# One pass of a graph kernel, share_sums, with its group loops written out on SyncE, DVE and PE

## The chip, the cores and the metric

The kernel runs on one core of one Trainium2 chip. The metric is the device time of one execution in microseconds. Before the change the median of 3 runs is 5484.96 us.

## What is computed

Four graph layers over the same graph: 3125 nodes with 128 features, 100000 edges sorted by their target node. The change lies in the last step of the first layer, the sum of projected messages:

```python
proj = jnp.einsum('nd,rdo->nro', x, W_r)
msg = proj[src, edge_type] * attn_mean[:, None]
out = jax.ops.segment_sum(msg, dst, num_segments=n_nodes) + bias
```

`attn_mean` is a softmax weight of each edge, a mean over four rules. The other three layers (two plain propagations and a transformer convolution) and the norms between them are not touched.

## The kernel before

Nodes stand in 25 tiles of 128 (`NT`). Edges are packed into steps of 128 edges that all point into one node tile; 4 steps (`GS`) are a group, and there are 808 steps in 202 groups (`net.GROUPS`). `NG` is 4: four slots of buffers, so a group n uses slot (n - 1) % 4. An edge's row in a step is a partition.

`relation_scores` gathers, for each edge, a 1 KB row from the fused table, uses its first half for the score, and SyncE writes the second half (the projected row) to the DRAM tensor `second_halves` (`p_rows`). Then the softmax shares are computed (`relation_shares`), and `share_sums` (line 2154) reads the projected rows back and sums them by target node. Three engines work in it:

- SyncE (`load`, line 2171) waits until a slot is free (semaphore `summed`), then issues one DMA of 256 KB, the group's projected rows, into `rows` (`V`, line 2173), counted on one semaphore per slot (`loaded[g]`).
- DVE (`body`, line 2182) waits for the same `summed`, then makes four one-hot matrices 128 x 128 (`share_onehot`, `OH`, line 2185): a column is hot where it is the edge's place in the node tile, and it holds the edge's share. The last one raises `weighed`.
- PE (`body`, line 2204) reads the node tile numbers of the group's four steps from SBUF into registers (`StepTiles.at`: the load is line 1548, the bound on the registers line 1549), waits for `weighed` and `loaded[g]`, and issues four matmuls (line 2209) that add one-hot transposed times rows to the node tile's place in PSUM (`tile_sums`, seven banks, all 25 tiles). The place is chosen by a register. In fp32 each matmul shows in the trace as two weight loads and two matmuls, 8 of each in a group. The last raises `summed`.

`summed` starts at 4, so SyncE and DVE may be four groups ahead of PE.

Before the pass PE sets the PSUM banks to zero with 14 records of matmuls (line 2202), after it PE closes them (line 2215), and DVE copies them out (line 2193).

All three engines go through the groups with `each_group` (line 1525): a hardware loop over passes of four groups, with the number of the pass in a register, 50 passes here, and the last two groups behind it with constants:

```python
    looped = min(iters or net.ITERS, net.GROUPS // NG)
    with eng.Fori(0, looped) as i:
        iteration(i)
    for i in range(looped, net.ITERS):
        iteration(i)
```

Inside the loop, a column of `dloc` and `share`, a row of `p_rows`, and the target value of a semaphore depend on that register, so they are worked out on the engine's own sequencer while it runs. Line 1533 is the loop's head and its end. The other large passes of the kernel, the gathers of `relation_scores` and of the convolution, are written out already, except for SyncE's `spill`.

Of the kernel before, what the change touches and what calls it, by code (L numbers as in the profile page):

```python
# [25 lines left out]
ALU = mybir.AluOpType  # L26
# [3 lines left out]
P = 128  # L30
# [3 lines left out]
GS = 4  # L34
NG = 4
# [5 lines left out]
def ceil_div(a, b):  # L41
    return -(-a // b)
# [1476 lines left out]
def groups_in(net, i):  # L1519


    return min(NG, net.GROUPS - i * NG) if isinstance(i, int) else NG


def each_group(net, eng, body, iters=None):


    def iteration(i):
        for g in range(groups_in(net, i)):
            body(i, g, i * NG + (g + 1), i * IT + g * GS)  # L1530
# [6 lines that stand above are left out]
# [617 lines left out]
def share_sums(net, p_rows):  # L2154

    nc, NT = net.nc, net.NT
    BANKS = ceil_div(NT, 4)
    with ExitStack() as sc:
        OH = net.sb(sc, "share_onehot", [P, NG, GS, P])
        V = net.sb(sc, "rows", [P, NG, GS, D])  # L2160
        zero = net.sb(sc, "zero_row", [P, 512])
        pS = net.ps(sc, "tile_sums", [P, BANKS, 4, P])
        place = pS[:, :, :, :].rearrange("p b e q -> p (b e) q")
        net.loops += 1
        sem = net.loop_sem
        loaded = [sem(f"rows_loaded{g}") for g in range(NG)]
        weighed, summed = sem("onehot_weighed"), sem("summed")
        with nc.Block() as block:
            @block.sync
            def _(sp):  # L2170
                def load(i, g, n, col):
                    sp.wait_ge(summed.sem, summed.after(n))
                    sp.dma_start(V[:, g, :, :], p_rows[bass.ds((i * NG + g) * P, P), :].rearrange(
                        "p (e d) -> p e d", d=D)).then_inc(loaded[g].sem, 16)

                each_group(net, sp, load)

            @block.vector
            def _(dve):
                dve.memset(zero[:, :], 0.0).then_inc(net.dve_done.sem, 1)  # L2180

                def body(i, g, n, col):
                    dve.wait_ge(summed.sem, summed.after(n))
                    for e in range(GS):
                        ins = dve.tensor_scalar(OH[:, g, e, :], net.iota[:, :], net.dloc[:, bass.ds(col + e, 1)],  # L2185
                                                net.share[:, bass.ds(col + e, 1)], ALU.is_equal, ALU.mult)
                    ins.then_inc(weighed.sem, 1)

                each_group(net, dve, body)
                dve.wait_ge(net.pe_done.sem, net.pe_done.after(1))  # L2190
                for b in range(BANKS):
                    a, z = 4 * b, min(NT, 4 * b + 4)
                    dve.tensor_copy(net.acc[:, a:z, 0:D], pS[:, b, 0:z - a, :]).then_inc(net.dve_done.sem, 1)
                dve.wait_ge(net.dve_done.sem, net.dve_done.after(BANKS + 1))

            @block.tensor
            def _(pe):
                tiles = StepTiles(net, pe, "tile")
                pe.sem_inc(summed.sem, NG)
                pe.wait_ge(net.dve_done.sem, net.dve_done.after(1))  # L2200
                for b in range(BANKS):
                    pe.matmul(pS[:, b, :, :], zero[:, 0:P], zero[:, :], start=True, stop=False, skip_group_check=True)

                def body(i, g, n, col):
                    tile = tiles.at(col + GS)
                    pe.wait_ge(weighed.sem, weighed.after(n))
                    pe.wait_ge(loaded[g].sem, loaded[g].after(16 * i + 16))
                    for e, t in enumerate(tile):
                        ins = pe.matmul(place[:, bass.ds(t, 1), :], OH[:, g, e, :], V[:, g, e, :], start=False,  # L2209
                                        stop=False, skip_group_check=True)  # L2210
                    ins.then_inc(summed.sem, 1)

                each_group(net, pe, body)
                for b in range(BANKS):
                    ins = pe.matmul(pS[:, b, :, :], zero[:, 0:P], zero[:, :], start=False, stop=True,
                                    skip_group_check=True)
                ins.then_inc(net.pe_done.sem, 1)
        net.dve_done.passed(BANKS + 1)
        net.pe_done.passed(1)
# [285 lines left out]
def build(nc, a, out):  # L2505
    N, E, R = a["x"].shape[0], a["src"].shape[0], a["L0_gnn_W_r"].shape[0]
    with ExitStack() as ctx:
# [39 lines left out]
        with ExitStack() as l0:  # L2547
# [44 lines left out]
            bucket_steps(net)  # L2592
            relation_shares(net, net.share[:, :])
            share_sums(net, p_rows)

        roots = sb("degree_roots", [P, 3, NT])
# [192 lines left out]
```

## Time and profile before

| | |
|---|---|
| median of 3 runs | 5484.96 us (5482.49 to 5486.36) |
| profiled execution, its own time | 5479.65 us |
| profiled execution, span | 5477.8 us |
| PE matmul busy | 3303.4 us, 60% |
| PE weight load busy | 2743.4 us, 50% |
| DVE busy | 4018.3 us, 73% |
| ACT busy | 2062.7 us, 38% |
| POOL busy | 2480.7 us, 45% |
| TensorE clock granted, mean | 0.737 of full speed |
| instructions in the profile | 81945 |

Times in the trace are microseconds from the start of the span; single instructions are in ns. PE is the stream of matmuls, PEld that of weight loads, and a name with q behind it (PEldq, DVEq, SPq) is that engine's sequencer: register work, branches, semaphore waits and the issue of DMAs, which don't count as busy. A row of the timeline merges neighbouring instructions of one line ("x8"), with the idle time before them and what ended it in brackets. The releaser is inferred. `share_sums` lies between about 1801 and 2102 us.

### The profile page before, as it was taken

The numbers are of one execution on the slowest core, as the hardware profiler recorded it, in microseconds if no ns is written. First come the engines' busy times: TensorE is split into PE (matmuls) and PEld (weight loads), VectorE is DVE, ScalarE is ACT, GpSimd is POOL, SyncE is SP. The second block draws the span as 40 slices with busy tenths as digits, with TensorE's granted clock in tenths as the row PEclk, the third lists the DMA queues.
The fourth block names the chain that finished last, engine by engine and source line by source line (L and its number), as shares of the span: only waits on it lengthen the run. The fifth ranks groups of instructions, "written<-read, shape, count | busy, mean of one in ns | idle before, by whom it ended". The sixth has DMA issues, their size and how long they took to land. (4 is left out here: it accounts for less than half of the span.)

```text
span 5477.8 us, 81945 instructions
## 1 busy us (share of the span) xinstructions
PE 3303.4 (60%) x19951; PEld 2743.4 (50%) x19952; DVE 4018.3 (73%) x11972; ACT 2062.7 (38%) x5007; POOL 2480.7 (45%) x2471
## 2 busy tenths in 40 slices
PE   0784555555531783666798576666663566666662
PEld 0332545455530562444797466566652456555652
DVE  5774787777656777999435587787877577878886
ACT  0574444444420000333100255555560155555552
POOL 0002777777750000000001777777740777777750
PEclk6886566766655996888898577777776577777776
DMA  4595555555531561444675666666650566666661
GB/s 109 236 377 197 150 149 150 149 150 149 153 109 41 159 186 58 198 202 201 267 279 184 173 198 202 200 199 200 199 156 24 161 196 201 199 199 199 200 175 37
DMA packets 607881, 955.06 MB, mean 174 GB/s; under 512 B 66169, under 2 KB 403497, under 8 KB 589819
## 3 DMA queue, kind: packets, MB, share of 16 engines
q1 hardware_dynamic: 484370, 625.02, 34.2%
q0 software_dynamic: 118064, 322.86, 21.4%
q10 hardware_dynamic: 5048, 2.49, 0.2%
q8 instruction: 175, 2.87, 0.2%
q14 instruction: 224, 1.83, 0.1%
HBM read 576.77 MB, written 373.33 MB: 173 GB/s over the span
## 5 line engine op out<-in xcount | busy, mean ns | idle before, releaser
L1514 POOL DMA_INDIRECT k_rows<-kv_conv,src_i x1616 | 1627.9, 1007 | 2040.3 <-DVEq L2021 1548.6
L1514 POOL DMA_INDIRECT k_rows<-fused_table,pidx_i x808 | 818.0, 1012 | 283.4 <-issue 169.1
L2056 PE MATMUL pQX<-QX,onehotT 128*128 x3232 | 675.8, 373 | 438.3 <-DVE weight_terms L1918 334.3
L2056 PEld LDWEIGHTS pQX<-QX,onehotT 128*128 128x128 f32 x3232 | 586.7, 269 | 500.9 <-issue 500.1
L2071 PE MATMUL pA<-summands,onehot_sum 128*128 128x136 f32 x3040 | 609.6, 360 | 258.3 <-DVE more_sums L1954 231.1
L1686 PE MATMUL pQX<-QX,onehotT 128*128 x1616 | 446.0, 446 | 456.1 <-DVE rule_scores L1651 442.7
L2121 ACT ACTIVATE away<-iota,dloc 128x128 f32<-128x128 f32 x1616 | 516.0, 390 | 537.8 <-PE pA L2071 530.6
L2071 PEld LDWEIGHTS pA<-summands,onehot_sum 128*128 128x128 f32 x3040 | 531.5, 256 | 317.2 <-DVE summands L1962 178.7
L1917 DVE TENSOR_TENSOR products<-k_rows,pQX 128x512 f32<-128x512 f32 x404 | 275.1, 681 | 489.4 <-DMA k_rows<-kv_conv,src_i 487.5
L1686 PEld LDWEIGHTS pQX<-QX,onehotT 128*128 128x128 f32 x1616 | 370.5, 287 | 478.5 <-issue 478.5
L2144 ACT CAST onehotT<-pT 128x512 f32<-128x512 bf16 x404 | 236.7, 586 | 514.1 <-PE pT L2048 507.1
L903 DVE TENSOR_SCALAR onehot_src<-iota_half,bucket_local 128x128 bf16<-128x128 bf16 x1408 | 405.3, 288 | 6.2 <-PEq L913 6.2
L904 DVE TENSOR_SCALAR onehot_dst<-iota_half,bucket_local 128x128 bf16<-128x128 bf16 x1408 | 405.3, 288 | 0.0
L1646 DVE TENSOR_TENSOR products<-k_rows,pQX 128x512 f32<-128x512 f32 x202 | 138.8, 687 | 256.3 <-DMA k_rows<-fused_table,pidx_i 247.2
L1727 ACT CAST onehotT<-pT 128x512 f32<-128x512 bf16 x202 | 118.3, 586 | 482.9 <-PE pT L1677 481.6
L2125 ACT ACTIVATE onehot_sum<-away,ones 128x512 f32<-128x512 f32 x404 | 291.7, 722 | 13.1
L942 ACT COPY counts<-counts_ps 128x512 f32<-128x512 f32 x352 | 180.7, 599 | 304.8 <-PE counts_ps L929 304.8
L1908 DVE TENSOR_TENSOR onehot<-iota,dloc 128x512 bf16<-128x512 f32 x408 | 279.2, 685 | 0.1
L1921 DVE TENSOR_REDUCE sums<-products 128x16 f32<-128x512 f32 x404 | 277.2, 686 | 0.0
L1962 DVE TENSOR_TENSOR summands<-v_rows_back,head_weights 128x512 f32<-128x512 f32 x404 | 276.7, 685 | 0.0
L2185 DVE TENSOR_SCALAR share_onehot<-iota,dloc,shares 128x128 f32<-128x128 f32 x808 | 224.6, 343 | 61.6 <-PE tile_sums L2209 58.5
L1714 ACT ACTIVATE away<-iota,slo 128x128 f32<-128x128 f32 x812 | 259.1, 393 | 27.3 <-PEq L639 27.3
(502 smaller groups left out, 6300.4 us busy)
## 6 DMA issues: line engine op xcount, KB each, us to landing
second_halves<-k_rows SPq DMA_DIRECT2D x606, 256.0 KB, 2.9
v_rows_back<-second_halves SPq DMA_DIRECT2D x404, 256.0 KB, 4.1
fused_table<-fused_rows SPq DMA_DIRECT2D x200, 512.0 KB, 5.1
pair_matrices<-counts SPq DMA_DIRECT2D x88, 1024.0 KB, 3.9
pair_counts<-pair_matrices SPq DMA_DIRECT2D x50, 1600.0 KB, 6.3
rows<-second_halves SPq DMA_DIRECT2D x202, 256.0 KB, 2.8
k_rows<-kv_conv,src_i POOLq DMA_INDIRECT x1616
k_rows<-fused_table,pidx_i POOLq DMA_INDIRECT x808
```

The costliest lines, as they stand in the source:

```text
L903: dve.tensor_scalar(OHS[:, b, e, :], iota[:, :], local[:, 1, col], None, ALU.is_equal)
L904: ins = dve.tensor_scalar(OHD[:, b, e, :], iota[:, :], local[:, 0, col], None, ALU.is_equal)
L1514: pool.indirect_dma_start(out=slots[:, g, e, :], out_offset=None, in_=table, in_offset=bass.IndirectOffsetOnAxis(ap=indices[:, k:k + 1], a ...
L1686: ins = pe.matmul(pQX[:, e, 0:D + XC], OT[:, b, e, :], net.QX[:, bass.ds(t, 1), 0:D + XC], start=True, stop=True)
L1908: dve.tensor_tensor(OH[:, (n - 1) % NG, :, :], wide(net.iota[:, :], 1, GS), wide(net.dloc[:, cols], 2, P), ALU.is_equal).then_inc(onehot_r ...
L1917: made = own(dve.tensor_tensor(PR[:, :, :], K[:, g, :, 0:D], pQX[:, :, 0:D], ALU.mult))
L1921: made = own(dve.tensor_reduce(R1[:, :, :], PR[:, :, :].rearrange("p e (h c) -> p e h c", h=H), AX, ALU.add))
L1962: dve.tensor_tensor(M[:, b, :, 0:D].rearrange("p e (h c) -> p e h c", h=H), V[:, g, :, :].rearrange("p e (h c) -> p e h c", h=H), wide(sco ...
L2056: ins = pe.matmul(pQX[:, e, 0:D + H], OT[:, (n - 1) % 2, e, :], net.QX[:, bass.ds(t, 1), 0:D + H], start=True, stop=True)
L2071: ins = pe.matmul(products_of(m, e), OS[:, b, e, :], M[:, b, e, :], start=True, stop=True)
L2121: ins = act.activation(away[:, e, :], net.iota[:, :], ACT.Abs, scale=-1.0, bias=net.dloc[:, col:col + 1])
L2125: act.activation(OS[:, b, :, :], away[:, :, :], ACT.Relu, scale=-1.0, bias=net.ones[:, 0:1]).then_inc(sum_onehot.sem, 1)
```

## The change

In `share_sums` alone, `each_group` is replaced by a Python loop over all 202 groups, so i, g, n and col are constants in the code of SyncE, DVE and PE. Nothing changes in what is computed, in the order, in the number of slots, or in the waits. PE still reads the node tile numbers from SBUF, and the matmuls' place in PSUM still comes from a register.

```diff
@@ -2165,15 +2165,20 @@
         loaded = [sem(f"rows_loaded{g}") for g in range(NG)]
         weighed, summed = sem("onehot_weighed"), sem("summed")
+
+        def every_group(body):
+            for n in range(1, net.GROUPS + 1):
+                body((n - 1) // NG, (n - 1) % NG, n, (n - 1) * GS)
+
...
                 def load(i, g, n, col):
                     sp.wait_ge(summed.sem, summed.after(n))
-                    sp.dma_start(V[:, g, :, :], p_rows[bass.ds((i * NG + g) * P, P), :].rearrange(
+                    sp.dma_start(V[:, g, :, :], p_rows[(n - 1) * P:n * P, :].rearrange(
                         "p (e d) -> p e d", d=D)).then_inc(loaded[g].sem, 16)
 
-                each_group(net, sp, load)
+                every_group(load)
...
                     for e in range(GS):
-                        ins = dve.tensor_scalar(OH[:, g, e, :], net.iota[:, :], net.dloc[:, bass.ds(col + e, 1)],
-                                                net.share[:, bass.ds(col + e, 1)], ALU.is_equal, ALU.mult)
+                        ins = dve.tensor_scalar(OH[:, g, e, :], net.iota[:, :], net.dloc[:, col + e:col + e + 1],
+                                                net.share[:, col + e:col + e + 1], ALU.is_equal, ALU.mult)
                     ins.then_inc(weighed.sem, 1)
 
-                each_group(net, dve, body)
+                every_group(body)
...
-                each_group(net, pe, body)
+                every_group(body)
```

In the built program, PE's second group of a pass, before (ISA rows are register work; in front of the first group of the pass stand the loop's rows of line 1533 instead of the first ISA):

```order
L1548 ISA
L1548 TENSOR_LOAD tile_t
L1549 ISA
L2209 ISA [waits loop5_rows_loaded1,loop5_onehot_weighed]
L2209 MATMUL tile_sums<-rows,share_onehot 128x128
L2209 ISA
L2209 MATMUL tile_sums<-rows,share_onehot 128x128
L2209 ISA
L2209 MATMUL tile_sums<-rows,share_onehot 128x128
L2209 ISA
L2209 MATMUL tile_sums<-rows,share_onehot 128x128
```

and the same group in the changed program, where the matmul line is 2214:

```order
L1548 TENSOR_LOAD tile_t
L1549 ISA
L2214 ISA [waits loop5_rows_loaded1,loop5_onehot_weighed]
L2214 MATMUL tile_sums<-rows,share_onehot 128x128
L2214 ISA
L2214 MATMUL tile_sums<-rows,share_onehot 128x128
L2214 ISA
L2214 MATMUL tile_sums<-rows,share_onehot 128x128
L2214 ISA
L2214 MATMUL tile_sums<-rows,share_onehot 128x128
```

One row of a group is gone, and with it the loop's own rows. PE's program grows from 14160 to 16111 rows.

On DVE a group inside the loop was, before:

```order
L2183 REGISTER_ALU
L2185 ISA [waits loop5_summed]
L2185 TENSOR_SCALAR share_onehot<-iota,dloc,shares 128x128
L2185 ISA
L2185 TENSOR_SCALAR share_onehot<-iota,dloc,shares 128x128
L2185 ISA
L2185 TENSOR_SCALAR share_onehot<-iota,dloc,shares 128x128
L2185 ISA
L2185 TENSOR_SCALAR share_onehot<-iota,dloc,shares 128x128
```

and three groups in the changed program, where that line is 2190:

```order
L2190 TENSOR_SCALAR share_onehot<-iota,dloc,shares 128x128 [waits loop5_summed]
L2190 TENSOR_SCALAR share_onehot<-iota,dloc,shares 128x128 x3
L2190 TENSOR_SCALAR share_onehot<-iota,dloc,shares 128x128 [waits loop5_summed]
L2190 TENSOR_SCALAR share_onehot<-iota,dloc,shares 128x128 x3
L2190 TENSOR_SCALAR share_onehot<-iota,dloc,shares 128x128 [waits loop5_summed]
L2190 TENSOR_SCALAR share_onehot<-iota,dloc,shares 128x128 x3
```

All of DVE's register work is gone. SyncE has 202 DMAs in a row, each with its wait, where there was a loop with register work before each.

## Rows read from the trace of the kernel before

**Rows 1.** The page: its totals, and the chain that ended last
```profile
PE 3303.4 (60%) x19951; PEld 2743.4 (50%) x19952; DVE 4018.3 (73%) x11972; ACT 2062.7 (38%) x5007; POOL 2480.7 (45%) x2471
...
DVE X L2641 0%
```
**Rows 2.** Busy time by stretch, the steady part of share_sums; columns in the first line
```profile
core 0: us, PE busy (x) PEld busy (x) DVE busy (x) ACT busy (x) POOL busy (x), PEclk, DMA share, GB/s
1816.00:2088.00 272.00, 223.55 (x1553) 187.57 (x1552) 216.06 (x775) 0.00 (x0) 0.00 (x0) 1.00 0.66 187
```
**Rows 3.** Timeline of PE's weight loads: start, us, instructions, idle time before
```profile
1949.26 0.97 PEld L2209 LDWEIGHTS tile_sums<-rows,share_onehot 128*128 128x128 f32 x8 [0.74 <-issue]
1950.58 0.97 PEld L2209 LDWEIGHTS tile_sums<-rows,share_onehot 128*128 128x128 f32 x8 [0.36 <-issue]
1951.85 0.97 PEld L2209 LDWEIGHTS tile_sums<-rows,share_onehot 128*128 128x128 f32 x8 [0.30 <-issue]
1953.16 0.97 PEld L2209 LDWEIGHTS tile_sums<-rows,share_onehot 128*128 128x128 f32 x8 [0.34 <-issue]
1954.86 0.97 PEld L2209 LDWEIGHTS tile_sums<-rows,share_onehot 128*128 128x128 f32 x8 [0.74 <-issue]
...
1960.47 0.97 PEld L2209 LDWEIGHTS tile_sums<-rows,share_onehot 128*128 128x128 f32 x8 [0.74 <-issue]
```
**Rows 4.** Timeline of all engines, the start of the pass
```profile
1801.48 4.01 DVE L2185 TENSOR_SCALAR share_onehot<-iota,dloc,shares 128x128 f32<-128x128 f32 x16
...
1810.24 3.73 PE L2209 MATMUL tile_sums<-rows,share_onehot 128*128 128x128 f32 x32
...
1815.78 0.97 PEld L2209 LDWEIGHTS tile_sums<-rows,share_onehot 128*128 128x128 f32 x8 [0.63 <-issue]
```
**Rows 5.** Timeline, the end of the pass: DVE's last groups, PE's groups 198, 201, 202
```profile
2086.59 1.12 DVE L2185 TENSOR_SCALAR share_onehot<-iota,dloc,shares 128x128 f32<-128x128 f32 x4 [0.21 <-PE tile_sums L2209]
...
2085.39 0.97 PEld L2209 LDWEIGHTS tile_sums<-rows,share_onehot 128*128 128x128 f32 x8 [0.36 <-issue]
...
2089.39 0.97 PEld L2209 LDWEIGHTS tile_sums<-rows,share_onehot 128*128 128x128 f32 x8 [0.46 <-issue]
2090.58 0.97 PEld L2209 LDWEIGHTS tile_sums<-rows,share_onehot 128*128 128x128 f32 x8 [0.22 <-issue]
```
**Rows 6.** Waits: us, times, longest; 1816 to 2088, and SP's from 1801
```profile
PEld tile_sums L2209 <- issue: 84.4, 194, 0.8
DVE share_onehot L2185 <- PE tile_sums L2209: 52.5, 145, 0.6
PE tile_sums L2209 <- DVE share_onehot L2185: 34.6, 98, 0.6
...
SPq L2173 <- PE tile_sums L2209: 156.7, 198, 7.5
```
**Rows 7.** Line 2173, the loads: ns min/median/max, first and last start
```profile
L2173 SPq DMA_DIRECT2D rows<-second_halves x202: 332/333/495, 1801.2 to 2086.6; - x101
L2173 SPq FUSED_REGOPS  x200: 46/46/58, 1801.1 to 2083.5; - x100
L2173 SPq MOVE rows<-second_halves x200: 29/29/29, 1801.2 to 2083.6; - x100
...
DMA to landing us min/median/max: 2.5/2.8/4.8
```
**Rows 8.** PE's sequencer in the pass, lines 1548, 1549, 2209, 1533
```profile
L1548 PEldq TENSOR_LOAD <-tile_t x202: 327/329/356, 1801.9 to 2089.8; - x101
L1548 PEldq FUSED_REGOPS  x150: 42/46/46, 1805.2 to 2087.1; - x150
...
L1549 PEldq FUSED_REGOPS  x202: 95/118/143, 1802.3 to 2090.2; - x101
...
L1549 PEldq FUSED_REGOPS  x2: 95/98/100, 2089.0 to 2090.2; - x2
...
L2209 PEldq FUSED_REGOPS  x808: 46/46/51, 1804.0 to 2090.9; - x162
...
L1533 PEldq FUSED_REGOPS  x50: 68/68/73, 1801.8 to 2083.2; - x50
...
L1533 PEldq COMPARE_BRANCH  x50: 83/215/236, 1812.4 to 2088.5; - x50
```
**Rows 9.** DVE: register work of line 2185, and a group in the timeline
```profile
L2185 DVEq FUSED_REGOPS  x800: 69/69/69, 1801.2 to 2084.0; - x160
...
1957.51 1.11 DVE L2185 TENSOR_SCALAR share_onehot<-iota,dloc,shares 128x128 f32<-128x128 f32 x4 [0.21 <-PE tile_sums L2209]
```
**Rows 10.** 2660 to 2965 us, plain layers: busy time, and the instruction queues
```profile
2660.00:2965.00 305.00, 304.06 (x2615) 295.94 (x2615) 105.57 (x303) 8.56 (x24) 0.00 (x0) 0.99 0.74 270
...
q8 instruction: 21, 0.34, 0.4%
q14 instruction: 4, 0.03, 0.0%
```

## The prediction

> **What bounds the kernel now.** The device time is the sum of stages behind barriers, so I first look for the stage that the edit touches. The page's totals [rows 1] only say that no engine is full over the whole span, and its chain of waits that ended last follows back only to one last DVE instruction, so neither says what a stage is worth. The stretch view [rows 2] does: from 1816 to 2088 us of the profiled span (the steady part of share_sums) PE computes for 223.55 of 272 us, DVE for 216.06, the DMA engines are 0.66 busy, ACT and POOL do nothing and TensorE is granted its full clock (1.00, 2.4 GHz). Nothing is full, so something between the work sets the pace.
>
> The timeline of weight loads [rows 3] shows the pace. A group is 4 steps, and one run of 8 weight loads. The runs start at 1949.26, 1950.58, 1951.85, 1953.16, then 1954.86: three gaps of 1.27 to 1.32 us and one of 1.70, again ending at 1960.47. One pass through the loop is 5.61 us, 1.40 a group. Over the stage, from group 6 (start 1815.78) to group 202 (2090.58) [rows 4, 5], 196 groups take 274.8 us, 1.402 each.
>
> What sets it? The wait table [rows 6] says that PE waited for DVE's one-hot 98 times, and DVE for PE 145 times. Both can't be the cause. Counting settles it: DVE ends its last group at 2086.59 + 1.12 = 2087.71, PE starts that group only at 2090.58 [rows 5], 2.9 us later. So the one-hots lie ready, and DVE waits for a free slot behind PE. The last load is issued at 2086.6 and lands in 2.8 us (median) [rows 7], 2089.4, again 1.2 us ahead. PE's array isn't the bound either: the queued groups 1 to 4 ran through in 3.73 us, 0.93 each [rows 4]. What is left is the idle time that the table puts to "issue" (84.4 us, 194 times [rows 6]): the time in which PE's sequencer works through what stands between the matmuls. Per group that is, in rows of their own, a tile-number load of 329 ns, register work of 118 ns (L1549), a 46 ns FUSED_REGOPS at L1548, and four of 46 ns at L2209, plus in each pass an ALU_OP, a COMPARE_BRANCH of 215 ns and a FUSED_REGOPS of 68 ns at L1533 [rows 8]. **PE's instruction handling bounds the pass.**
>
> **PE, the term that counts.** Unrolled, the column is a constant, so the FUSED_REGOPS at L1548 and the seam of the loop go. The tile-number load, L1549 and the four at L2209 stay: tile numbers are still read at run time. The trace of before has this very code at its end, since groups 201 and 202 stand behind the loop without it: their runs start at 2089.39 and 2090.58 [rows 5], 1.19 us apart, against 1.27 to 1.32 inside a pass. It fits the parts: about 0.1 us for the removed instruction with its handling, and L1549 at 95 to 100 ns there against a median of 118 [rows 8]. One pair is thin evidence, but nothing is nearer. I take 1.19 us for each of the 196 steps from group 6 to 202: 233.2 us in place of 274.8, **41.6 us less**. By the seam apart: 1.70 - 1.19 = 0.51 in each of some 49 passes is 25 us, and 3 x (1.30 - 1.19) x 49 is 16 us. Ends: 1.30 if only the seam goes (196 x 1.30 = 254.8, a gain of 20 us), and 1.16 if the constant column makes the shorter handling everywhere (227.4, a gain of 47 us). The array's 0.93 is no reachable end, as the tile-number load stays.
>
> The Trainium skill (Advanced Engine Details and Errata, Control Flow Timing) gives a compare-and-branch about 108 ns; the row of this trace has 215 ns for PE's. By the page's figure the seam would give back some 0.1 us less in each of 49 passes, and the sum would be about 36 us; the measured gap between runs decides.
>
> **DVE.** Each group loses four FUSED_REGOPS of 69 ns, and an ALU_OP or the seam, on its sequencer [rows 9]. The engine computes behind that: 16 one-hots took 4.01 us with no wait [rows 4], 1.00 a group, below 1.19 and, by the count above, ready before they are needed. Priced at nothing; what covers it is PE's 1.19. Without that cover its own 1.0 would be the pace.
>
> **SyncE.** Each of 200 loads loses a FUSED_REGOPS (46), a MOVE (29) and its share of a seam [rows 7]. SP waits for PE 156.7 us in this stage [rows 6], so that work is hidden, except that about 0.1 us goes between a freed slot and its load, which helps. The number and size of DMAs stay (202 of 256 KB).
>
> **Start and end.** Groups 1 to 4, the 14 opening matmuls, group 5 (which waits for its load) and the closing matmuls stay. Gain there: 0.
>
> **What is late next.** A slot is freed when group n ends; then its load must land before group n + 4. From rows 5: group 198 starts at 2085.39, and the load that its end releases is issued at 2086.6 [rows 7], 1.2 us later. With 2.8 us to landing and about 0.2 for PE to take it up, the circle is 4.2 us; four groups give 5.6 now and 4.76 then. It stays open by about 0.55 us. The DMA share rises from 0.66 to 0.66 x 1.402 / 1.19 = 0.78. A later stage of this kernel runs at a share of 0.74 and 270 GB/s [rows 10]; the new rate here would be 187 x 1.402 / 1.19 = 220 GB/s.
>
> **Sum.** 5479.65 us, the profiled execution's own time (span 5477.8), less 41.6 is 5438. The median of the runs is 5484.96, 5.3 higher, so the forecast is **5443.4 us**. A measurement of this kernel can tell about 0.2%, 11 us, from no change.
>
> **Rivals.**
> (1) The loads become the bound. Landing varies from 2.5 to 4.8 us [rows 7]. The circle binds once landing passes 4.76 - 1.4 = 3.36 us. At 3.65 the pace is 5.05 / 4 = 1.26, a gain of 28 us, 5457. At the 4.8 of the slowest load it is 6.2 / 4 = 1.55, and 196 x 0.148 = 29 us are lost: 5514, slower; that decides from 4.2 us on. For it: four loads at once gave the 4.8, and a higher rate crowds them. Against it: the median is 2.8 at a share of 0.66, and 0.78 is a modest step. 9% for the mild form, 2% for the harsh one. The Trainium skill (DMA: Bandwidth & Descriptors, Latency and other measured facts) has HBM access at 0.2 us on average and 2 us at high load, which would push landing to the harsh form; the rows here only show that 187 GB/s isn't such a load.
> (2) **Instruction fetch becomes the bound, and the kernel slower.** A loop of five groups' code is replaced by 202 groups' code, which must be read in while it runs. In the stretch from 2660 to 2965 us, also straight code, the instruction queues moved 0.37 MB for 5230 PE records and 327 of DVE and ACT, about 66 bytes each, at 1.21 KB/us [rows 10]. A group here has 23 instructions on PE (8 weight loads, 8 matmuls, 7 others), 4 on DVE, 1 on SP: 1.85 KB. If 1.21 KB/us were all that fetch can do, a group would take 1.53 us, and 196 x 0.125 = 24 us would be lost: 5509. It decides from 1.85 / 1.402 = 1.32 KB/us downward. Against it: in that stretch PE was busy 304.06 of 305 us, so fetch held nothing up there and 1.21 is not its ceiling; per us PE took 17 instructions there, and would take 23 / 1.19 = 19 here. 3%.
> (3) The wait table is right and DVE sets the pace: a wait of 0.21 and 1.11 of work in turn [rows 9], 1.32 a group, a gain of 16 us, 5469. The count against it is clear. 4%.
> (4) Nothing is gained, because the handling between matmuls isn't what held PE: 5485. 2%. What remains, 80%, is the forecast.
>
> **How the numbers follow.** Faster by over 0.2%: 80 + 9 + 4 = 93%. Within: 2%. Slower: 2 + 3 = 5%. The range runs from 1.16 us a group (5437.6), with some 3 us below for what new places in the code may shift elsewhere, to the end where only the seam goes (gain of 20 us, 5464.6): 5434 to 5464. It takes in the mild form of (1).
>
> **What would show it.** In the profile of the changed kernel the runs of 8 weight loads at the matmul line are evenly 1.19 us apart, with no fourth gap that is longer; FUSED_REGOPS at L1548 and all rows at L1533 in this stage are gone; from the first run of group 6 to that of 202 some 233 us pass; the DMA share there is about 0.78, landing stays under 3.3 us; the instruction queues move about 0.37 MB in the stage. Uneven gaps in fours, with landing over 3.4 us, would speak for (1); a stall after every 256 instructions or so for (2); even gaps of 1.3 for (3). Wrong altogether: any stage other than this one moving by more than 3 us.

## The result, and the profile after

The changed kernel takes 5452.74 us (median of 4 runs, 5443.23 to 5456.18) against 5483.73 us for the kernel before, run beside it (median of 4). The ratio is 0.9947, 95% interval 0.9935 to 0.9959: 29 us faster, give or take 7. The forecast was 41.6 us less (a ratio of 0.9924), in a range of 5434 to 5464 us, which holds the median.

The profiled execution took 5456.18 us, with a span of 5454.3. Where the time went shows at the edges of the stage. In the timeline of the changed kernel (start, us, engine, line) these are the clearing of the zero row ahead of the pass, PE's groups 6 and 202, and the copy out of PSUM behind them:

```profile
1803.36 0.48 DVE L2185 MEMSET zero_row<- 128x512 f32 x1 [9.70 <-PEq L2300]
...
1817.33 0.97 PEld L2214 LDWEIGHTS tile_sums<-rows,share_onehot 128*128 128x128 f32 x8 [0.36 <-issue]
...
2065.45 0.97 PEld L2214 LDWEIGHTS tile_sums<-rows,share_onehot 128*128 128x128 f32 x8 [0.21 <-issue]
...
2072.66 3.88 DVE L2198 COPY acc<-tile_sums 128x512 f32<-128x512 f32 x7 [9.56 <-PE tile_sums L2220]
```

From group 6 to group 202 it is now 2065.45 - 1817.33 = 248.1 us, where it was 274.8 [rows 4, 5]: 26.7 us less, 1.266 a group. The span fell by 23.5 us, so all other stages together came out 3.2 us longer, a part of it (2.3 us) before this pass begins. Behind the pass the same DVE instructions, taken at eight points up to the end, start 23.1 to 25.7 us earlier than before, so as far as these points show, no other stage moved by more than 3 us. In a second execution of the changed kernel (e11 below) they start 29.5 us earlier just behind the pass and up to 38.7 further on: two executions of one kernel differ by more than that.

The stretch view of the steady part, as in [rows 2]:

```profile
1817.40:2065.50 248.10, 226.70 (x1569) 191.44 (x1569) 215.84 (x776) 0.00 (x0) 0.00 (x0) 0.99 0.70 207
```

The weight loads, which were in fours of 1.3, 1.3, 1.3 and 1.7 us [rows 3], stand in an even row, and then one is late:

```profile
1820.87 0.97 PEld L2214 LDWEIGHTS tile_sums<-rows,share_onehot 128*128 128x128 f32 x8 [0.18 <-issue]
1822.06 0.97 PEld L2214 LDWEIGHTS tile_sums<-rows,share_onehot 128*128 128x128 f32 x8 [0.22 <-issue]
1823.23 0.97 PEld L2214 LDWEIGHTS tile_sums<-rows,share_onehot 128*128 128x128 f32 x8 [0.20 <-issue]
1824.38 0.97 PEld L2214 LDWEIGHTS tile_sums<-rows,share_onehot 128*128 128x128 f32 x8 [0.18 <-issue]
...
1840.10 0.97 PEld L2214 LDWEIGHTS tile_sums<-rows,share_onehot 128*128 128x128 f32 x8 [0.21 <-issue]
1841.38 0.97 PEld L2214 LDWEIGHTS tile_sums<-rows,share_onehot 128*128 128x128 f32 x8 [0.31 <-issue]
1842.53 0.97 PEld L2214 LDWEIGHTS tile_sums<-rows,share_onehot 128*128 128x128 f32 x8 [0.18 <-issue]
1844.95 0.97 PEld L2214 LDWEIGHTS tile_sums<-rows,share_onehot 128*128 128x128 f32 x8 [1.46 <-issue]
1846.17 0.97 PEld L2214 LDWEIGHTS tile_sums<-rows,share_onehot 128*128 128x128 f32 x8 [0.26 <-issue]
```

The plain gaps are 1.15 to 1.19 us (the median of all is 1.18), as forecast. But the group that starts at 1844.95 comes 2.42 us after its neighbour. Of the 196 gaps 22 are over 1.35 us. The eight over 2 us stand at groups 28, 49, 84, 94, 117, 127, 139 and 184, and with smaller ones at 17, 39, 72, 107, 150, 162, 172 and 194 they make a row with steps of 10 to 13 groups, and one of 23. Three others (34, 66, 97) stand about 32 groups apart. The sequencer's rows lost what the change took out and nothing more; L1548 has no register work left and L1549 is down from 118 to 95 ns [rows 8]:

```profile
L1549 PEldq FUSED_REGOPS  x199: 95/95/95, 1813.1 to 2065.1; - x199
...
L1548 PEldq TENSOR_LOAD <-tile_t x199: 330/333/350, 1812.7 to 2064.7; - x199
```

The wait table has a line that it had for one group of 0.2 us only, at the start of the pass; here is the whole stage of the changed kernel, PE's waits, and of its line of loads (2178) the first row and the landing:

```profile
PE tile_sums L2214 <- DMA rows<-second_halves: 11.3, 17, 2.0
PE tile_sums L2214 <- DVE share_onehot L2190: 5.4, 7, 1.3
```
```profile
L2178 SPq DMA_DIRECT2D rows<-second_halves x202: 327/328/1071, 1803.3 to 2062.0; - x101
...
DMA to landing us min/median/max: 2.5/3.0/5.3
```

The median of landing moved from 2.8 only to 3.0 us, the DMA share from 0.66 to 0.70. So the loads as a whole are no bound; single ones are late. Here are two neighbours, by the DMA view of a short stretch with one issue each (last number: us to landing): the load issued at about 1839 and the one issued at 1840.1, which is the one that group 28 (1844.95) waits for; then the instruction queue in the stretch from 1842 to 1843.4, in which that load is in flight:

```profile
rows<-second_halves SPq DMA_DIRECT2D x1, 256.0 KB, 3.0
...
rows<-second_halves SPq DMA_DIRECT2D x1, 256.0 KB, 4.6
...
q8 instruction: 1, 0.02, 4.3%
```

One packet of 16 KB of code runs while the late load is on its way. It holds one of the 16 DMA engines for 4.3% x 16 x 1.4 = 0.96 us, about as long as a whole row load keeps each engine busy (0.66 x 1.40 = 0.92 us before). The 18 packets of this queue in the pass took 0.88 to 1.67 us each. Over the pass (1812 to 2066) the instruction queues of the changed kernel show this, where the whole stage before had one packet on each:

```profile
q8 instruction: 18, 0.29, 0.5%
q14 instruction: 7, 0.06, 0.1%
```

18 packets over 202 groups is one every 11 groups. PE has 23 instructions in a group, so 11 groups are 253, and 16384 bytes over 253 is 65 a piece, the 66 of the forecast's estimate. That is the spacing of the long gaps. Behind the first packet, which comes at group 2, each of the other 17 has a load in flight that takes more than 3.5 us. The theory with which the experiments start (A): **PE's own code, read in packets of 16 KB, delays a row load that is in flight, and PE waits for that load, since four slots leave it only 3.4 us.** Against it B: PE stands still because its own code isn't there yet. C: the loads lack bandwidth in general. D: landings are late by chance.

### The profile page after: what moved, and what is told of

It is laid out like the page before. It is cut to its first block and busy times, and to the rows that moved or that the text cites. A ratio compares the mean times of both kernels' runs of the same rounds, so it can differ in the third digit from the quotient of the medians.

```text
span 5454.3 us, 79839 instructions
## 1 busy us (share of the span) xinstructions
PE 3296.6 (60%) x19951; PEld 2738.4 (50%) x19951; DVE 4016.9 (74%) x11972; ACT 2062.2 (38%) x5007; POOL 2481.4 (45%) x2471
## 5 line engine op out<-in xcount | busy, mean ns | idle before, releaser
L903 DVE TENSOR_SCALAR onehot_src<-iota_half,bucket_local 128x128 bf16<-128x128 bf16 x1408 | 367.1, 261 | 5.8 <-PEq L913 5.8
L904 DVE TENSOR_SCALAR onehot_dst<-iota_half,bucket_local 128x128 bf16<-128x128 bf16 x1408 | 366.8, 261 | 0.0
```

The costliest lines, as they stand in the source:

```text
L903: dve.tensor_scalar(OHS[:, b, e, :], iota[:, :], local[:, 1, col], None, ALU.is_equal)
L904: ins = dve.tensor_scalar(OHD[:, b, e, :], iota[:, :], local[:, 0, col], None, ALU.is_equal)
```

## The experiments

The stretch 1822 to 2020 us lies in the steady part of the pass in every run. The stretch view of it gives the pace directly: 198 us times 8 over the number of weight loads. For the kernel before:

```profile
1822.00:2020.00 198.00, 162.76 (x1132) 136.61 (x1131) 157.49 (x566) 0.00 (x0) 0.00 (x0) 1.00 0.66 187
```

| kernel | weight loads in 198 us | us a group | groups 6 to 202, us | ratio to before, 95% |
|---|---|---|---|---|
| before | 1131 | 1.40 | 274.8 | |
| changed | 1247 | 1.27 | 248.1 | 0.9947 (0.9935 to 0.9959) |
| e2, only PE looped | 1129 | 1.40 | 275.0 | 1.0003 (0.9994 to 1.0013) |
| e3, only PE written out | 1280 | 1.24 | 242.6 | 0.9948 (0.9933 to 0.9963) |
| e1, six slots | 1344 | 1.18 | 231.7 | 0.9920 (0.9906 to 0.9934) |
| e5, no loads | 1471 | 1.08 | 211.0 | one run |
| e4, three slots | 1058 | 1.50 | 293.8 | one run |
| e7, three slots, PE looped | 1080 | 1.47 | 286.6 | one run |
| e10, PE in a loop of 20 groups | 1196 | 1.32 | 259.3 | 0.9979 (0.9970 to 0.9988) |
| e11, changed, again | 1271 | 1.25 | 242.8 | 0.9951 (0.9938 to 0.9965) |
| e6, six slots, eight tile numbers at once | 1483 | 1.07 | 209.1 | 0.9881 (0.9864 to 0.9897) |
| e8, e6 with one wait on PE | 1536 | 1.03 | 202.5 | 0.9872 (0.9855 to 0.9888) |

The kernel before was run again beside each set of runs, and its median moved between 5474.75 and 5483.73 us. So the ratios can be compared with each other, and the times of different sets can't. The pass is read from one execution of each kernel, and the two of the changed kernel differ by 5.3 us in it.

### Which engine's loop it was

e2 puts PE alone back into its loop:

```diff
-                every_group(body)
+                each_group(net, pe, body)
```

> SyncE and DVE written out, PE back in its loop. All theories that have PE's sequencer as the bound: no gain, within 3 us of the kernel before (5484), since PE's seam and its register work stay; no long gaps, since PE fetches next to nothing, landing median 2.8. If DVE or SyncE had set the pace: most of the 31 us gained.

It can't be told from the kernel before: ratio 1.0003, and 1129 weight loads in the stretch where before has 1131. PE's branch is back at its old length, with nothing gained from SyncE's and DVE's:

```profile
L1533 PEldq COMPARE_BRANCH  x50: 83/215/234, 1816.6 to 2092.6; - x50
```

Behind its start PE waits for no load, though six loads, 32 groups apart (34, 66 and so on), land after 3.8 to 4.1 us. DVE's own code of 4 instructions a group fills 8 KB in about 32 groups, the packets of the second instruction queue. A landing of 4.1 us is harmless at a pace of 1.40, where the circle leaves 4.2.

e3 does the reverse, SyncE and DVE looped as before and PE written out:

```diff
-                    sp.dma_start(V[:, g, :, :], p_rows[(n - 1) * P:n * P, :].rearrange(
+                    sp.dma_start(V[:, g, :, :], p_rows[bass.ds((i * NG + g) * P, P), :].rearrange(
...
-                every_group(load)
+                each_group(net, sp, load)
```

with the same for DVE's body.

> PE written out, SyncE and DVE back in their loops. PE's sequencer as the bound, theory A: base gap of 1.18 us as in the changed kernel, the long gaps every 11 groups stay and are 0.15 us longer each, since a load is issued 0.18 instead of 0.03 us after its slot is free: 3 to 5 us slower than the changed kernel, about 5456. If the loops of SyncE or DVE counted for themselves: 5465 or more.

5450.51 us, ratio 0.9948: the whole gain of the change. That it would be 3 to 5 us slower than the changed kernel isn't borne out, and the intervals, 8 us wide to each side, are too wide to exclude it. SyncE's register work does delay each load by 0.15 us (it is issued 0.18 instead of 0.03 us behind the matmul that frees its slot). But as DVE fetches next to no code in it (the second instruction queue has one packet in the pass, for 7 in the changed kernel), the late loads at groups 34, 66, 97 are gone. That the two about cancel is likely, not shown. So the change is PE's alone, and e2 shows that writing out SyncE and DVE brings nothing.

### What the long gaps are

e1 gives rows and one-hots six slots instead of four (`V`, `OH`, the semaphores `loaded`, the start value of `summed`, and the slot number):

```diff
+    SLOTS = 6
...
-        OH = net.sb(sc, "share_onehot", [P, NG, GS, P])
-        V = net.sb(sc, "rows", [P, NG, GS, D])
+        OH = net.sb(sc, "share_onehot", [P, SLOTS, GS, P])
+        V = net.sb(sc, "rows", [P, SLOTS, GS, D])
```

> The changed kernel with six slots of rows and one-hots instead of four. Theory A (an instruction fetch of PE delays the load that is in flight, and PE waits for that load): a slot is freed two groups earlier, so a load has 6 x 1.18 - 1.4 = 5.7 us to land, more than any landing seen (5.3). The gaps over 1.3 us go, the pass takes 196 x 1.18 = 231 us from group 6 to 202 instead of 248, and the kernel is some 17 us faster than the changed one, 5436 us. Theory B (PE itself stands still while its own code comes in): the long gaps every 11 groups stay, no gain, 5453 us. Theory C (the loads lack bandwidth): landing grows with more in flight, and the gain is under 8 us.

No gap over 1.35 us is left, and 196 groups take 231.7 us for an expected 231. The median is 5434.58 us, the ratio 0.9920. The stretch and PE's waits in the pass:

```profile
1822.00:2020.00 198.00, 192.47 (x1344) 162.14 (x1344) 186.96 (x676) 0.00 (x0) 0.00 (x0) 1.00 0.76 224
```
```profile
PEld tile_sums L2215 <- issue: 42.1, 194, 0.4
DVE share_onehot L2191 <- PE tile_sums L2215: 3.0, 16, 0.2
PE tile_sums L2215 <- DVE share_onehot L2191: 1.0, 6, 0.2
```

The wait for a DMA is gone. Yet the fetch goes on, and landings are as late as before (0.25 MB of code in q8 from 1820 to 2020; landing up to 4.6 us behind the first loads; of 28 loads over 3.5 us behind the sixth, 23 had a packet of PE's code starting during their flight or half a us before, and three more one of DVE's). B falls: the same code is fetched in the same packets, and PE doesn't stop for it. C falls too: with more in flight and 224 GB/s in place of 208 the median of landing stays at 3.0.

e5 takes the loads away. The rows are set to one before the pass, so the projected rows are left out of the result:

```diff
-                every_group(load)
+                pass
...
+                dve.memset(V[:, :, :, :], 1.0).then_inc(net.dve_done.sem, 1)
...
-                    pe.wait_ge(loaded[g].sem, loaded[g].after(16 * i + 16))
```

> The changed kernel without the 202 loads: the rows stand in SBUF as ones, so this pass multiplies the one-hots by ones and leaves the projected rows out. Theory A: with no load to wait for, the gaps are 1.18 us throughout and none is over 1.35, although the instruction fetch is the same; 196 groups in 231 us, and the span about 17 us shorter than that of the changed kernel. Theory B: the long gaps every 11 groups stay. Theory C says as A here.

No long gap, as A has it, and B has none left to explain. But the pace is 1.08, not 1.18: 211.0 us. That is 20 us less than e1, and no load held e1 up. What went with the load is PE's wait on it: a group has two semaphores to wait for, one rides on the first register instruction of the matmuls, the other needs an instruction of its own. In the changed kernel that row is

```profile
L2212 PEldq EVENT_SEMAPHORE  x202: 51/51/51, 1806.0 to 2065.3; - x101
```

and e5 has no such row. So 51 ns, about 0.1 us with what lies around it, is the likely price of the second wait; the loads' traffic went too, and no run takes the wait alone away with PE as the bound. PE's stretch in e5 is nearly solid:

```profile
1822.00:2020.00 198.00, 197.31 (x1472) 177.75 (x1471) 196.70 (x740) 0.00 (x0) 0.00 (x0) 1.00 0.01 2
```

DVE's busy time looks full too, but its one-hot records are 0.34 us long and start 0.257 apart, so that number hides short waits. DVE isn't the bound here: it ends its one-hots 2.0 us ahead of PE's group in the median.

Is it the code of PE, or chance (D)? With three slots the loads bind all the time, so every late landing counts. e4 has all written out, e7 the same with PE in a loop of 12 groups:

```diff
-                every_group(body)
+                LOOP = 4 * SLOTS
+                looped = net.GROUPS // LOOP
+                with pe.Fori(0, looped) as i:
+                    for k in range(LOOP):
+                        body(i * 4 + k // SLOTS, k % SLOTS, i * LOOP + (k + 1), i * (LOOP * GS) + k * GS)
```

> The changed kernel with three slots. The loads now set the pace: a group's start to the next load's issue 1.20 us, landing 2.95, 0.23 to take it up, 4.38 us for three groups, 1.46 a group. Theory A: every late load counts in full, so every 11 groups, where PE's code comes in, a gap of 2.5 to 3.5 us; 196 groups take 286 us plus 17 x 1.0 to 1.5, some 305 to 310 us. Theory D (landings are late by chance, whatever is fetched): long gaps at no fixed distance, here and in the next kernel alike.

> Three slots as in the run before, but PE in a loop of 12 groups, so it fetches no code in the pass; SyncE and DVE written out. The circle stays 1.46 a group, above PE's own 1.30. Theory A: the late loads every 11 groups are gone, what is left is one about every 32 groups, at DVE's own code (128 instructions); 196 groups take 286 to 293 us, 15 to 20 less than with PE written out. Theory D: as many late loads as in the run before, the same 305 to 310 us.

293.8 against 286.6 us. The instruction queues from 1820 to 2020, of e4 first and then of e7:

```profile
q8 instruction: 12, 0.20, 0.4%
q14 instruction: 5, 0.04, 0.1%
```
```profile
q14 instruction: 5, 0.04, 0.1%
q8 instruction: 1, 0.02, 0.0%
```

and PE's waits for loads over the pass, in the same order:

```profile
PE tile_sums L2215 <- DMA rows<-second_halves: 57.8, 130, 2.2
```
```profile
PE tile_sums L2215 <- DMA rows<-second_halves: 46.8, 130, 1.0
```

Without PE's packets the longest wait falls from 2.2 to 1.0 us, and the loads that land after 3.5 us or more in e7 are, behind the first 15, 34, 66, 98, 130 and 194 alone, DVE's distance. In e4 there are also 38, 49, 84, 94, 116, 150, 161 and 182. PE's gaps say it more plainly. Over 1.75 us e4 has 24, and 17 of them form one unbroken row from group 16 to 194 in steps of 10 to 12 groups; e7 has eight, 13 and 15 at its start and then 34, 66, 98, 130, 162 and 194. So D falls, and A's cause stands. Its size was overstated: 7 us, where 15 to 20 were expected, and e4 as a whole came out at 293.8 for an expected 305 to 310 (e7's 286.6 lies in its 286 to 293). Each is one execution, and 7 us is hardly more than two executions of the changed kernel differ by, so it is the places of the gaps that decide and not this number. That fewer loads are in flight with three slots may be why a packet of code delayed them by less; no run shows it.

e11 is the changed kernel once more.

> The changed kernel once more, beside the run before: theory A wants the gaps over 1.35 us at the same groups (17, 28, 39, 49 and so on, every 11) with other sizes, some 245 to 250 us for 196 groups, and 28 to 33 us less than the kernel before. If the late loads are chance, they stand at other groups.

The gaps over 1.35 us stand at groups 17, 27, 34, 39, 50, 62, 72, 84, 95, 105, 125, 128, 140, 151, 161 and 173: 13 of the 16 lie within one group of a long gap of the first execution, with other sizes (2.04 us at 27, where the first had 2.42 at 28). Places alone may shift with the pace; measured against this execution's own packets, 14 of the 16 stand two or three groups behind the start of a packet of PE's code, 34 two behind one of DVE's, and only 125 behind none. 242.8 us for 196 groups, ratio 0.9951. The 5 us between the two profiles is the size of the late landings, which varies from one execution to the next.

Does a packet slow the whole load? A load raises its semaphore 16 times (the kernel waits for 16 more per load), once for each of 16 parts. The DMA view of the changed kernel from 1812 to 2066 us shows the parts, 16 small packets and 128 of data for each of 198 loads:

```profile
DMA packets 28537, 52.27 MB, mean 206 GB/s; under 512 B 3168, under 2 KB 3168, under 8 KB 28512
```

The trace keeps the time of every raise, and landing is the last of the 16. For the late load of group 28, 15 parts are in 2.39 to 2.78 us after the issue, and one at 4.61. For group 94, the worst, 15 are in by 3.27 and one at 5.31. Of the 38 loads over 3.5 us behind the sixth, 34 have a last part more than 0.4 us behind the others; in the median of all loads it is 0.07 us behind. So one part of sixteen is held up, while the other fifteen come as usual (all in by 2.9 us, in the median of these 38). That is what a packet of code on the same one of the 16 DMA engines would do.

### The two parts of PE's term

e10 has PE in a loop whose body is 20 groups, five passes of the old one.

> Four slots, SyncE and DVE written out, PE in a loop whose body holds 20 groups, so a tenth of the code and a seam once in 20 groups. The two parts of the term of the sum told apart: the seam is 0.4 us over a gap of 1.30, so 196 groups at 1.30 and 10 seams are 259 us, 16 us less than before, 5468; the other 16 to 20 us, PE's register work for the column, stay. No long gaps every 11 groups, since PE fetches no code. If the seam of a large body costs more (its start has to be fetched again): 11 seams of over 1 us, 5475.

The weight loads around one seam:

```profile
1965.59 0.97 PEld L2214 LDWEIGHTS tile_sums<-rows,share_onehot 128*128 128x128 f32 x8 [0.34 <-issue]
1966.86 0.97 PEld L2214 LDWEIGHTS tile_sums<-rows,share_onehot 128*128 128x128 f32 x8 [0.30 <-issue]
1968.58 0.97 PEld L2214 LDWEIGHTS tile_sums<-rows,share_onehot 128*128 128x128 f32 x8 [0.75 <-issue]
1969.91 0.97 PEld L2214 LDWEIGHTS tile_sums<-rows,share_onehot 128*128 128x128 f32 x8 [0.37 <-issue]
```

259.3 us for 259, with a gap of 1.72 us every 20 groups and 1.30 between. So the seam, 0.4 us over a plain gap of 1.30, costs no more for a body five times as long. Some 39 seams fewer are the 15.5 us gained here, all 49 would be 19.6. Of the 43.1 us between before and e1, the same PE code with no load holding it up, 23.5 are left for the column's register work, 0.12 a group. By the runs it is 5464.26 us, ratio 0.9979. The row of long gaps every 11 groups is gone at four slots too: besides the seams, the gaps over 1.35 us stand at 13, 16, 17, 34, 98, 130 and 194 alone.

### Past the changed kernel

The runs say what PE's sequencer pays for: a load of tile numbers, a second wait, and slots too few. e6 takes six slots, as in e1, and loads eight tile numbers for two groups (the slots and the registers are left out here):

```diff
-                    tile = tiles.at(col + GS)
+                    if n % 2:
+                        pe.load(regs[0], net.tile_t[0:1, col + GS:col + 3 * GS])
+                        held[:] = [pe.snap(r, min_val=0, max_val=NT - 1) for r in regs[0]]
+                    tile = held[GS * ((n - 1) % 2):GS * ((n - 1) % 2) + GS]
```

> Six slots, and one load of eight tile numbers for two groups in place of two loads of four. PE's instruction handling as the bound: a tile-number load and the register work behind it are 0.33 + 0.1 us and more; one of two goes, so a gap of 1.18 becomes 0.95 to 1.08 on average, with DVE's 1.02 a group as the floor: 196 groups in 200 to 212 us instead of 232, 5405 to 5415. If loading eight registers takes twice as long as four: no gain, 5435.

5420.96 us, ratio 0.9881, 209.1 us: at the slow end of what was expected. The other theory, that eight registers take twice as long as four, is nearly right for the load itself:

```profile
L2213 PEldq TENSOR_LOAD <-tile_t x101: 587/592/607, 1804.0 to 2023.4; - x101
```

One load of eight is 592 ns and two of four are 2 x 333; the register work behind it is 150 ns in place of 2 x 95. By these rows 0.06 us a group are saved, and the pace fell by 0.11. The rest must be what lies around the rows that are gone; no row shows it.

e8 also moves the wait for the load to DVE, whose `weighed` PE waits for anyway:

```diff
                     for e in range(GS):
+                        if e == GS - 1:
+                            dve.wait_ge(loaded[g].sem, loaded[g].after(16 * i + 16))
                         ins = dve.tensor_scalar(OH[:, g, e, :], net.iota[:, :], net.dloc[:, col + e:col + e + 1],
...
-                    pe.wait_ge(loaded[g].sem, loaded[g].after(16 * i + 16))
```

> As the run before, and the wait for the load moves from PE to DVE, ahead of its last one-hot, so PE has one wait a group (without the loads the gap was 1.07 instead of 1.18: a second wait costs PE's sequencer 0.1 us). PE would go under 1.0, and DVE's 16 one-hots in 4.0 to 4.1 us set the pace, 1.02 a group: 196 groups in 201 us, 5404. If DVE's wait for the loads holds it up (its lead over PE is needed to cover them): gaps over 1.3 us come back every 11 groups, 5415 or more.

5414.40 us, ratio 0.9872 (0.9855 to 0.9888), 202.5 us for an expected 201. This beats both kernels, by some 70 and some 40 us. The stretch shows the new bound:

```profile
1822.00:2020.00 198.00, 194.46 (x1537) 178.69 (x1536) 196.88 (x767) 0.00 (x0) 0.00 (x0) 1.00 0.83 256
```

DVE is busy for 196.88 of 198 us, with the loads at 256 GB/s. In e6 it is busy for 196.27 us too, with 746 one-hots instead of 767, but that number hides short waits, as in e5. The starts of the one-hots, here of groups 21 to 180, tell the two apart. Inside a group they are 0.256 us apart in both. From a group's last to the next one's first it is 0.257 us in e8, so nothing comes between, and 0.293 in the mean of e6, where DVE most likely still waits a little for PE. DVE ends its one-hots 4.0 us ahead of PE's group in e6 and 0.46 in e8 (medians). So e6 is still at PE's pace, and e8 at DVE's, 4 x 0.257 = 1.03 us a group.

The late loads haven't gone. In e8 they hold up DVE, ahead of the last one-hot of a group:

```profile
DVE share_onehot L2193 <- DMA rows<-second_halves: 0.9, 2, 0.6
```

From one-hot to one-hot there are 0.32 to 0.96 us in place of 0.257 at groups 32, 44, 81, 106, 142 and 154, each three or four groups behind a packet of PE's code (28, 40, 78, 102, 138, 151). Together that is 1.6 us of 202.5.

## Why the prediction was right, and where it was off

- **What bounds the pass: right.** PE's instruction handling, against the wait table, which names DVE. Shown from both sides: e2 (PE looped, the others not) gains nothing, e3 (only PE written out) gains all. e5, which drops one instruction of the sequencer together with the loads, speeds up by 0.1 us a group.
- **The term for PE, 1.19 us a group: right as PE's own pace, mis-sized as the pace of the pass.** The plain gap is 1.18, and where nothing disturbs it (e1) 196 groups take 231.7 us, for 233.2 forecast. In the changed kernel they take 248.1 (242.8 in e11). The sum lacked 15 us (10) of late loads: of its 41.6 us, 26.7 came in the pass (32.0 in e11); the runs as a whole show 29 (27). That the time still lies in the range is owed in part to the range, which was drawn wide enough for the mild form of rival (1). (Its upper end should read 5465.0: 5484.96 less 20.)
- **The step that failed is "What is late next".** It took the circle at the median landing, 2.8 us, found it open by 0.55 us, and gave only 11% to a load that lands later. The number to hold against 3.36 us is the late landing, and the late ones aren't drawn from the spread of before. The new code makes them, by being fetched: 3.5 to 5.3 us beside PE's packets, against 3.0 in the median, with one part of sixteen late.
- **Rival (1), the loads as the bound, 11%.** Neither form came true. Landing rose by 0.2 us in the median. But its mechanism, a load that lands past 3.36 us, is what took 10 to 15 us, in one group in eleven. The worst landing, 5.3 us, is above the 4.8 of the harsh form, yet rare. The 2 us of HBM access at high load that the Trainium skill gives (DMA: Bandwidth & Descriptors, Latency and other measured facts) isn't seen: at 256 GB/s (e8) the loads land in 3.2 us in the median.
- **Rival (2), fetch slows PE, 3%.** It fell as put: fetch never starved PE (e1, e5), and the stage moved 0.35 MB of code for an estimated 0.37. What it missed is that fetch delays loads. The two rivals were priced apart, and what happened is one acting through the other.
- **Rival (3), DVE sets the pace:** no, DVE out of its loop gains nothing (e2). **Rival (4), nothing is gained:** no, the gain is clear of noise.
- **DVE and SyncE at nothing:** right (e2, e3). **Seam and register work** were split as 25 and 16 us, with the seam at 1.70 - 1.19. Counted as e10 has it, 0.4 over 1.30 and the register work in all groups, the forecast's own split is 20 and 21.6, and measured are 19.6 and 23.5: right.
- **The share of DMA** was forecast at 0.78, and is 0.70 where late loads cost time and 0.76 where they cost none (e1).
- **The Trainium skill's figure for a compare-and-branch** (Advanced Engine Details and Errata, Control Flow Timing) would have made the sum 36 us, nearer to the result, but for a wrong reason: where late loads cost nothing the pass gains 43 us (e1), and PE's branch still takes 215 ns in e2.

**What stays open.** That packets of code delay loads is shown by e4 against e7 and by e10, and that they delay one part of sixteen by the semaphore's raises. That this is so because both want the same one of the 16 DMA engines fits, but no row here names the engine. The packet's own time isn't all of it: the part of group 94 comes 2.0 us behind the others, beside a packet of 0.96, and in e2 packets of 0.31 to 0.54 us go with parts 0.9 to 1.6 us late. Why one packet costs PE over 1 us and the next little is open as well. So is why some loads land late with no packet near: 2 of the 38 over 3.5 us in the changed kernel, but 15 of 52 at e8's 256 GB/s.

## What to carry to other kernels

Where a loop's body is short and its engine isn't full although all its inputs lie ready, count the sequencer's own rows between two pieces of work: a register load (0.33 us for four registers, 0.59 for eight), a second semaphore wait (about 0.1), a register-computed column (0.12) and a loop's seam (0.4) are the pace, and straight code takes only the last two away. Straight code is read in over the DMA engines, in bursts: before writing a loop out, hold the slack of the transfers in flight against their late landing and not their median, and give the ring one or two more slots with the same edit. And write out only the engine that sets the pace; the others gained nothing here and fetched code as well.

## What the runs showed of the hardware that was not expected

- A 16 KB packet of instructions (0.88 to 1.67 us long in the changed kernel) goes with a landing of 3.5 to 5.3 us for a 256 KB load in flight, median 3.0, and only one of the load's 16 parts is late. DVE's 8 KB packets do the same on a smaller scale (3.8 to 4.1 us in e2, one load in 32).
- The second wait of a group, 51 ns as a row, is worth about 0.10 us of pace (1.18 in e1, 1.08 in e5, where the loads are gone as well).
- One load of eight tile numbers takes 592 ns, one of four 333. One in place of two, with six slots, brings 1.18 to 1.07 us a group (e6).
- DVE's one-hots of 128 x 128 in fp32 start 0.257 us apart while each record is 0.34 us long, so DVE can show 196 of 198 us busy and still wait for PE (e6).
- Six slots at 224 GB/s show no loss of pace to the loads (e1), and at 256 GB/s 1.6 of 202.5 us (e8): the pass was never short of bandwidth.
